# Last stage with a quarter of the expert sum on GpSimd and its end on VectorE; first layer on columns loaded in 128-byte runs

## The diff under test

In the last network GpSimd makes the quarters of the odd slots (256 values per partition, one per pair) after its halves; TensorE adds four operands in place of three (two of 256 columns, two of 128) and no longer x; VectorE loses its quarters and instead adds the PSUM sum to x and writes `x_cols`, which ScalarE did. On TensorE the pair's sum comes after both slots' experts. In the first layer x is loaded straight into columns: 16 transfers whose runs are 128 bytes, in place of 4 with runs of 1 KB. Layer L0 works on columns, turns b in place of a, V0 is gone, and F0's LN is woven into L0's output phase; F0's logits wait until L0's last output product is read from PSUM.

```diff
-        X_LOADED = [[(x_in[q * LOADS // Q], 16)] for q in range(Q)]
+        X_LOADED = [[(x_in[q * LOADS // Q], 16 * G)] for q in range(Q)]
...
-        v0.ready = x_done(t0)
-        f0.ready = [turned(v0)] * Q
+        f0.ready = x_chunks(t0)
...
+        f0.banks_free = [(t0.s["o_mul"], t0.at["o_mul"] + S // 4)]
...
-                lhs, rhs = AT, ABt[:, 1]
+                lhs, rhs = BT, ABt[:, 0]
...
+                    if b == 0:
+                        wait_all(pe, L.banks_free)
...
             def add_up(j):
-                pe.wait_ge(L.s["e_quart"], L.at["e_quart"] + j + 1)
+                pe.wait_ge(L.s["e_half"], L.at["e_half"] + min(2 * j + 2, S - 1))
+                if j < EPAIRS - 1:
+                    pe.wait_ge(L.s["e_quart"], L.at["e_quart"] + j + 1)
+                else:
+                    pe.wait_ge(L.s["e_last"], L.at["e_last"] + 2)
...
-                pe.matmul(o, ident[:, :], pair_x(j), start=True, stop=False)
-                for e in range(2):
-                    m = pe.matmul(o, ident[:, :], HALVES[:, j % 4, e, :, :], start=False, stop=(e == 1))
-                m.then_inc(L.s["e_sum"], 1)
+                pe.matmul(o, ident[:, :], HALVES[:, j % 4, 0, :, :], start=True, stop=False)
+                for e in (2, 3):
+                    pe.matmul(o[:, 0:GC], ident[:, :], HALVES[:, j % 4, e, 0, :], start=False, stop=False)
+                pe.matmul(o, ident[:, :], HALVES[:, j % 4, 1, :, :], start=False, stop=True).then_inc(L.s["e_sum"], 1)

             for j in range(EPAIRS):
                 expert(2 * j)
+                expert(2 * j + 1)
                 if j >= SUM_LAG:
                     add_up(j - SUM_LAG)
-                expert(2 * j + 1)
...
-            for j in range(EPAIRS):
-                act.wait_ge(L.s["e_sum"], L.at["e_sum"] + j + 1)
-                act.activation(pair_x(j), bank(6 + j % 2, 2 * GC).rearrange("p (s g c) -> p s g c", s=2, g=G), ACT.Copy)\
-                    .then_inc(L.s["done"], 1)
...
-            def quarter(j):
...
+            def add_pair(j):
+                dve.wait_ge(L.s["e_sum"], L.at["e_sum"] + j + 1)
+                dve.tensor_tensor(pair_x(j), pair_x(j), bank(6 + j % 2, 2 * GC).rearrange("p (s g c) -> p s g c", s=2, g=G),
+                                  ALU.add).then_inc(L.s["done"], 1)

             for j in range(EPAIRS):
                 weigh(2 * j)
-                if j >= 1:
-                    quarter(j - 1)
                 weigh(2 * j + 1)
+                if j >= SUM_LAG:
+                    add_pair(j - SUM_LAG)
             dve.wait_ge(L.s["e_mul"], L.at["e_mul"] + S)
             half_sum(dve, S - 1, "e_last")
-            quarter(EPAIRS - 1)
+            dve.wait_ge(L.s["e_last"], L.at["e_last"] + 1)
+            quarter_sum(dve, EPAIRS - 1, "e_last")
+            for j in range(EPAIRS - SUM_LAG, EPAIRS):
+                add_pair(j)
...
+        def quarter_sum(eng, j, done="e_quart"):
+            halves = HALVES[:, j % 4, :, 1, :]
+            eng.tensor_tensor(halves[:, 0:2], halves[:, 0:2], halves[:, 2:4], ALU.add).then_inc(f3.s[done], 1)
...
                 half_sum(pool, s)
+                if s % 2:
+                    pool.wait_ge(L.s["e_half"], L.at["e_half"] + s + 1)
+                    quarter_sum(pool, s // 2)
...
-                f = slice(q * NC // G // LOADS, (q + 1) * NC // G // LOADS)
-                sp.dma_start(XR[:, :].rearrange("p (g f) -> p g f", g=G)[:, :, f], D4[:, :, f]).then_inc(x_in[q], 16)
+                r = slice(q * S // LOADS, (q + 1) * S // LOADS)
+                for g in range(G):
+                    sp.dma_start(XC4[:, g, r, :], D4[:, g, r, :]).then_inc(x_in[q], 16)
...
-            tri_pool(pool, t0, None)
-            ln_pool(pool, f0)
+            tri_pool(pool, t0, f0)
...
-            turn_x_pe(pe, v0)
```

More of the change, by code:

```diff
@@ L122, in build @@
         AB = sb("ab", [N, 2 * NC])
-        AT = ZT
+        BT = ZT
         GATE = sb("gate", [N, NC])
@@ L216, in wait_all @@
                 eng.wait_ge(s, v)
-        t0 = stage("L0", "norm weights ones tri", "at_ps at_act at_dve", src=XR, scratch=XC, eps=0, e2=EPS)
-        v0 = stage("V0", "turn_x", src=XR, dst=XC)
+        t0 = stage("L0", "norm weights ones tri", "bt_ps bt_act bt_dve", src=XC, scratch=XR, eps=0, e2=EPS)
         f0 = stage("F0", "norm turn", "w_dve lg_ps lg_act pad best top neg cand_ps cand fin mk_ps mk sel exp esum tot_ps tot w wt_ps"
@@ L523, in tri_pe @@
             if L is t0:
-                lhs, rhs = AT, ABt[:, 1]
+                lhs, rhs = BT, ABt[:, 0]
                 for b in range(C // 4):
-                    turn_pe(pe, L, b, lambda c: ABt[:, 0, c, :], "at_ps", "at_act", "at_dve")
+                    turn_pe(pe, L, b, lambda c: ABt[:, 1, c, :], "bt_ps", "bt_act", "bt_dve")
             for b in range(C // 4):
                 if L is t0:
-                    pe.wait_ge(L.s["at_dve" if b % 2 else "at_act"], L.at["at_dve" if b % 2 else "at_act"] + b // 2 + 1)
+                    pe.wait_ge(L.s["bt_dve" if b % 2 else "bt_act"], L.at["bt_dve" if b % 2 else "bt_act"] + b // 2 + 1)
                 if b >= 4:
@@ L587, in tri_act @@
                 for b in range(0, C // 4, 2):
-                    turn_copy(act, L, b, AT[:, 4 * b:4 * b + 4, :], "at_act", "at_ps")
+                    turn_copy(act, L, b, BT[:, 4 * b:4 * b + 4, :], "bt_act", "bt_ps")
             warm_table(act, ACT.Sqrt)
@@ L656, in tri_dve @@
                 for b in range(1, C // 4, 2):
-                    turn_copy(dve, L, b, AT[:, 4 * b:4 * b + 4, :], "at_dve", "at_ps")
+                    turn_copy(dve, L, b, BT[:, 4 * b:4 * b + 4, :], "bt_dve", "bt_ps")
             for b in range(1, C // 4, 2):
@@ L1554, in _ @@
         def _(sp):
-            X4, D4 = blocks(XR), x_d.rearrange("i (g s) c -> i g (s c)", g=G)
+            XC4, D4 = blocks(XC), x_d.rearrange("(g s) j c -> j g s c", g=G)
             for q in range(LOADS):
@@ L1566, in _ @@
             out4 = out_d.rearrange("(g s) j c -> j g s c", g=G)
-            XC4 = blocks(XC)
             for b in range(S // 4):
@@ L1596, in _ @@
             ln_act(act, t0)
-            tri_act(act, t0, None)
-            turn_x_copy(act, v0, 0)
-            ln_act(act, f0)
+            tri_act(act, t0, f0)
             f0_act(act)
@@ L1622, in _ @@
                     tri_weights2_dve(dve, t0)
-            tri_dve(dve, t0, None, {
+            tri_dve(dve, t0, f0, {
                 4: lambda dve: tri_weights1_dve(dve, t1), 8: lambda dve: tri_weights1_dve(dve, t3), 12: lambda dve: rec_weights1_dve(dve, r1),
                 16: lambda dve: rec_weights1_dve(dve, r2), 20: f0_weights_dve})
-            turn_x_copy(dve, v0, 1)
-            ln_dve(dve, f0)
             f0_dve(dve)
```

## The program it belongs to

```python
# first layer: i, j are the grid's rows and columns, c its channels
zn = layernorm(layernorm(x))
a = sigmoid(zn @ Wga + bga) * (zn @ Wla + bla)
b = sigmoid(zn @ Wgb + bgb) * (zn @ Wlb + blb)
k = einsum('bimc,bmjc->bijc', a, b)
x = x + sigmoid(zn @ Wgo + bgo) * (layernorm(k) @ Wlo + blo)
...                                   # router network, three more layers
# last network: 8 experts, the best 2 of each position, 32 channels
expert_out = einsum('bnd,edc->bnec', zn, expert_w) + expert_b
x = x + (top_p * expert_out[the two chosen]).sum()
```

## Baseline

| | us |
|---|---|
| median of three runs | 635.97 |
| the profiled execution's own time | 635.63 |
| its span | 633.8 |
| first four turns of the output phase (L556) start, first layer | 64.02 |
| the same, second layer (its output phase has the next LN woven in) | 216.48 |
| turn stage V0: first turn (L732) to the LN's first moments (L291) | 88.42 to 94.89 |
| last weigh (L1495) ends | 626.40 |
| last copy to `x_cols` (L1451) ends | 629.96 |
| the four products of an even slot (L1419, timeline) | 0.71 |
| VectorE's last quarter (L1502), with GpSimd idle | 0.69 |
| one 64 KB store, issue to landing (median) | 1.9 |
| four turns (L385) and one logits step (L781) of F0, low clock, then full clock | 0.85 + 1.71, then 0.44 + 0.86 |
| first moments (L291) of the kernel in the chain of waits | 5.35 |
| last LN multiply of the first layer (L331) ends | 24.96 |

### One profiled run, no edit

One profiled execution on the slowest core, in us unless ns is written; L12 is line 12 of the kernel. 1 busy time (PEld: TensorE's weight loads), 2 busy tenths in 40 slices (PEclk: granted clock), 3 DMA queues, 4 the chain that ended last, 5 costly groups with the idle time before them and its releaser, 6 DMA issues.

```text
span 633.8 us, 8605 instructions
## 1 busy us (share of the span) xinstructions
PE 459.8 (73%) x3018; PEld 356.8 (56%) x3018; DVE 404.0 (64%) x1151; ACT 247.9 (39%) x594; POOL 239.1 (38%) x310
## 2 busy tenths in 40 slices
PE   3878747799575955698569976699599747548774
PEld 2457634577342843398449974399357637424443
DVE  6795459534878397501954459600977593699995
ACT  2676534401474443465440005466388532000000
POOL 2793555000576087100140003200368484146553
PEclk9899977786799895899859997989589965569999
DMA  6000000000000000000000000000000000002222
GB/s 213 1 2 1 1 2 0 0 2 0 2 1 1 1 1 1 0 2 1 2 0 1 1 2 1 1 2 1 2 0 2 1 2 0 1 0 34 33 34 33
DMA packets 19577, 6.02 MB, mean 9 GB/s; under 512 B 17068, under 2 KB 19244, under 8 KB 19501
## 3 DMA queue, kind: packets, MB, share of 16 engines
q1 hardware_dynamic: 19534, 5.46, 3.8%
HBM read 3.36 MB, written 2.10 MB: 9 GB/s over the span
## 4 chain that ended last, share of the span: by engine, by line
PE 44%; DVE 32%; POOL 11%; issue 7%; ACT 5%; DVEq 0%; POOLq 0%
DVE moments L291 6%; PE psum L1241 6%; POOL z L1520 5%; PE psum L1002 5%; PE psum L1001 4%; DVE ab L646 4%; PE psum L505 4%; DVE z L299 4%; PE psum L535 4%; PE psum L385 4%; PE psum L1023 2%; PE psum L546 2%; PE psum L1392 2%; POOL gate L712 2%; POOL z L331 2%
## 5 line engine op out<-in xcount | busy, mean ns | idle before, releaser
L331 POOL TENSOR_TENSOR z<-z,stats 128x496 f32<-128x496 f32 (+1 forms) x64 | 67.0, 1046 | 144.3 <-DVE z L299 144.3
L385 PE MATMUL psum<-ident,z 128*128 128x128 f32 x256 | 57.5, 368 | 45.5 <-POOL z L331 45.5
L385 PEld LDWEIGHTS psum<-ident,z 128*128 128x128 f32 x256 | 40.7, 189 | 75.2 <-POOL z L331 51.1
L505 PE MATMUL psum<-wp_L,z_t 64*128 64x320 f32 x384 | 65.2, 476 | 12.5 <-DVE tmp L646 6.2
L320 ACT ACTIVATE z_t<-psum 128x512 f32<-128x512 f32 x56 | 40.1, 721 | 58.6 <-PE psum L385 58.6
L505 PEld LDWEIGHTS psum<-wp_L,z_t 64*128 64x128 f32 x384 | 35.8, 196 | 36.8 <-issue 31.6
L291 DVE BATCH_NORM_STATS2 moments<-x_cols 128x6 f32<-128x64 f32 x384 | 53.2, 213 | 1.5 <-POOL x_cols L717 1.1
L328 POOL MEMSET z<- 128x16 f32 x32 | 4.0, 125 | 124.8 <-DVE z L299 124.8
L1520 POOL TENSOR_TENSOR z<-gate 128x512 f32<-128x512 f32 x31 | 39.1, 1282 | 30.2 <-DVE gate L1495 30.1
L1094 ACT ACTIVATE ab<-psum,mv 128x128 f32<-128x128 f32 x112 | 41.2, 368 | 20.2 <-PE psum L1002 9.9
L1002 PE MATMUL psum<-ab,R_vt 128*128 128x128 f32 x224 | 49.0, 303 | 0.0
(11 more groups left out here) (244 smaller groups left out, 972.4 us busy)
## 6 DMA issues: line engine op xcount, KB each, us to landing
x_rows<-in_x_dram SPq DMA_DIRECT2D x4, 512.0 KB, 7.1
out_dram<-x_cols SPq DMA_DIRECT2D x32, 64.0 KB, 1.9
par<-in_par_dram SPq DMA_DIRECT2D x1, 644.5 KB
w<-in_w_dram SPq DMA_DIRECT2D x1, 264.0 KB
w<-in_w_dram SPq DMA_DIRECT2D x1, 256.0 KB
mask<-in_mask_dram SPq DMA_DIRECT2D x1, 64.0 KB
row<-in_row_dram SPq DMA_DIRECT2D x1, 3.3 KB
w2l<-in_w2l_dram SPq DMA_DIRECT2D x1, 2.0 KB
```

What stands on the lines that cost most here:

```text
L331: pool.tensor_tensor(Z4[:, r, :, 0:c], Z4[:, r, :, 0:c], RSTD[:, q].unsqueeze(3).to_broadcast([N, SQ, G, c]), ALU.mult).then_inc(L.s["z"], 1)
L385: m = pe.transpose(bank(b % 2)[:, k * N:(k + 1) * N], block_of(Z)(4 * b + k), ident[:, :])
L505: m = pe.matmul(bank(slot_bank(s) + h, 2 * 5 * C), ZT[rows, s, :], wp[l][rows, :, :], start=True, stop=True)
```

## Forecast, written ahead of the run

The prediction took TensorE and GpSimd together as the last stage's limit, at 3.5 to 3.6 us a pair. Last stage, first layer and load summed to 636 - 9 - 6 + 3 = 624 us, range 616 to 632.

## On the chip

New time over old: 0.9695, so faster.

The changed kernel takes 615.62 us (median of four runs, 615.41 to 615.95) against 635.53 us for the kernel before on the same chip: a ratio of 0.9695, 95% interval 0.9654 to 0.9735. Each experiment further down is set against the kernel before on its own chip, so that number varies a little.

A forecast was written before the change was run, and what follows sets the result against it.

The forecast's parts named there:

- The quarter's wait as the target: Last stage: VectorE's quarter takes 1.74 us a pair, only 0.69 us of it work; the change takes it off VectorE.
- The new limit: Last stage: TensorE near 3.4 us and GpSimd at 3.3 us limit together, 3.5 to 3.6 us a pair; fifteen pairs save 10 us.
- the tail: End of the last stage, behind the last weigh: grows by about 1 us, leaving the stage's net saving at 9 us.
- The first layer: V0 and F0's separate LN go, the output phase grows; candidates start near 107.5 instead of 113.12, saving 6 us.
- The load: Start of the kernel: x in short runs makes the first layer's LN end about 3 us later, a cost of 3 us.
- The forecast of 13 us for the transfer: Load: x's 16384 packets at the stores' price of 12.8 ns each take 13 us.
- the parameters: Load: the parameters wait behind the first of x's packets; no size given.
- the end of the layer normalization: First layer: LN keeps up with most of x's load and ends about 3 us later.
- The feared case: Load: short reads don't overlap, x takes 61 us, the kernel 659 us; chance of any slower result 0.05.

## Afterwards

### Why the prediction was right in direction and 8 us short

**The main cause, shown.** 13.9 of the 19.9 us come from the last stage (with the new last stage alone the kernel took 621.42 us against 635.32). There a pair of slots fell from 4.25 to 3.22 us, because VectorE's quarter sum (the second fold of the expert products) no longer meets GpSimd's half sum (the first fold). Before, the quarter became ready 0.05 us after GpSimd had started its next half of 1.25 us, and took 1.74 us for 0.69 us of work, fourteen times. It is the meeting that cost, not the quarter's size or engine. With the full quarter left on VectorE, the add of x moved there and GpSimd doing only halves, the kernel took 617.67 us and the quarter 0.69 us; with TensorE's old order as well, 617.42 us in one execution. And in the old kernel, with only the quarter moved behind both weighs (the multiplications by the weights) and both slots' experts ahead of the sum on TensorE, it took 620.50 us against 636.81. Ending the meeting isn't enough by itself: with the quarter moved and TensorE's order left, the quarter took 0.68 us, but TensorE's odd experts waited behind the sum that needed it, and the kernel took 640.76 us against 635.43.

The Trainium skill, "SBUF — State Buffer", section "Who interferes with whom", says that a VectorE instruction with two SBUF inputs and a GpSimd instruction that reads SBUF share a read port that the first to start holds for its whole length: "Issue order, not op shape, decides who blocks." The traces agree on both sides: 1.74 us for the quarter when GpSimd was first, and 3.01 us in place of 2.49 for two of GpSimd's halves when VectorE was. The weighs and the adds from PSUM, with one SBUF input and one PSUM input, took 1.22 and 0.42 us beside a busy GpSimd in every run.

**The quarter's wait as the target: right, its remedy too narrow.** The prediction read 1.05 of the 1.74 us as a wait for GpSimd and said that the change takes it away by taking the quarter off VectorE. The wait did go, but it goes without that too, and the half of the quarter that GpSimd took over was worth nothing: made on VectorE between the weighs it took 0.42 us, and the last stage 58.6 us in place of 58.4. With a quarter left on VectorE, what keeps it from waiting is the add of x between the second weigh and the next pair: GpSimd's halves then ended 0.04 us before the quarter started.

**The new limit: the right engine, mis-sized by 0.3 us a pair.** This is the step that failed most. The prediction put TensorE near 3.4 us, GpSimd at 3.3 and the pair at 3.5 to 3.6; measured are 3.22. It added the lengths of two rows of matmuls that overlap (0.71 and 1.13 us), where their distances from start to start are 0.64 and 1.07, and then put the pair 0.1 to 0.2 us above TensorE's own time, with no row for it; TensorE has no gap between pairs. Over 15 pairs that is 15.5 us saved in place of 10. TensorE sets the pace by itself, not together with GpSimd: with GpSimd's quarters left out of the sum the pairs stayed at 3.21 us. GpSimd's own 3.3 us a pair was right (3.25), and so was the tail: last weigh to last write of `x_cols` grew from 3.56 to 4.45 us, 1 us being foretold. In that tail the two engines still meet once: VectorE's last half took 1.38 us, and 0.68 us without GpSimd's quarters.

**The first layer: 6 us foretold, nearly 8 measured.** From the new last stage alone (621.42 us) to the whole change with x in long runs (613.61 us) it is 7.8 us. No run separates the turn stage that went from the layer normalization that was woven in. The prediction let the next network's logits start near 95, from the second layer's distance of 30.8 us, and the candidates at 107.5. Measured are 94.22 (a distance of 30.4 us) and 106.58. That the points of time fit so well is in part luck: the load moved them 2 us later, and the profiled execution of the kernel before, from which they were counted, had lost 2 us to a low TensorE clock. Counted from the phase's first output turns to the candidates, the old first layer took 49.9 us at the full clock (61.88 to 111.79), 0.8 more than the 49.1 of the profiled execution that the prediction went by, and the new one took 42.8 us, 0.7 less than its 43.5. The first layer and its load together are worth 5.8 us (621.42 to 615.62), where the prediction had 3.

**The load: 3 us foretold, 2.0 measured.** With x loaded in runs of 1 KB and all else as changed (the grid transposed, the work the same) the kernel took 613.61 us, against 615.62. The forecast of 13 us for the transfer fits the 13.6 us estimated from the DMA summaries, and the layer normalization kept up with it: VectorE waited for x 0.16 us in all. Most of the cost lies where the prediction had seen a wait too, at the parameters, which land behind the first short runs and let VectorE start on the weights at 8.24 in place of 6.81 us. The mis-sized term is the end of the layer normalization, 3 us later by the prediction and 2.2 us by the traces (27.18 against 24.96). The feared case, short reads one after another over 61 us, did not come. On the reason for the longer transfer, the Trainium skill, "DMA: Bandwidth & Descriptors", section "Specifications", names 512 B as the least size for full rate; the trace agrees in kind, with 58.8% of sixteen engines over 30 us for the same bytes that took 35.4% in long runs.

### What to carry to other kernels

When an add of two SBUF operands on VectorE takes longer beside a busy GpSimd than alone, look at which of the two started first, and move the instruction to where GpSimd has just finished (or has queued work of its own that it can afford to delay) before you move or split the work. Then check every list in which something waits for the moved result: moving the quarter behind both weighs made the kernel 0.8% slower with TensorE's old order, and 2.4% faster with its order moved too. When one engine will be the new limit, sum its instructions from start to start, not by their lengths, and look for a lowered clock in the baseline's profile before you take a stretch of it as typical.

### What the runs showed of the hardware

- The wait between VectorE and GpSimd goes both ways: 1.74 in place of 0.69 us for the quarter, or 3.01 in place of 2.49 us for two halves. The 0.52 us that GpSimd lost is what was left of the quarter's 0.69 us when GpSimd was ready, 0.16 us behind its start (581.86 and 582.02); VectorE, 0.05 us behind a half of 1.25 us, lost 1.05 us.
- Loads of 128-byte runs from HBM cost about as much as stores of them, 13.3 ns a packet (an estimate from the DMA summaries) and 12.8 ns: 2 MB kept sixteen engines about 7 us longer than in 1 KB runs, and VectorE's first moments started at 5.51 in place of 5.27 us.
- In 4 of the 10 profiled executions TensorE's granted clock stood at its lower level, 1.2 GHz, for 3 to 4 us between 26 and 34 us (0.66 to 0.70 over the 5 us around it); in others of the same first-layer code it stayed at 2.4 GHz there. The output phase then started 2 to 3 us later (64.02 against 61.88, 66.67 against 63.79). In the 5 us ahead of the slice with the fall TensorE was busy 3.33 us in the kernel before and 2.84 us in the one with the odd slot's quarter on VectorE; over the same 5 us the changed kernel had 2.74 us and no fall behind it. What set it off stays open.
